# Statistics one tile further ahead of the normalisation in the first pass of two slot layers

## The chip, the cores and the metric

The kernel runs on all 8 cores of one Trainium2 chip, each core working on one of the 8 sequences of the batch. The metric is the device time of the slowest core in microseconds. The change is judged by the median of several executions.

## The reference

Per sequence, `x` has 4096 tokens of 1024 features. Four residual layers follow one another, each on a layer-normalised copy of `x`:

```python
x = x + attn_a(layernorm(x))      # softmax attention in windows
x = x + ffn(layernorm(x))         # slot layer, first time   (f1)
x = x + attn_b(layernorm(x))      # recurrent attention (RWKV kind)
x = x + ffn(layernorm(x))         # slot layer, second time  (f2)
```

The slot layer needs the whole sequence before it can give anything back:

```python
h = gelu(concat(x, slot_mean) @ w1 + b1)          # 512 features per token
logits = (h @ w2 + b2) / (abs(tau) + 0.1)         # 64 slots
alpha = softmax over the 8 largest logits, zero elsewhere
si = einsum('ts,td->sd', alpha, x) / alpha.sum(0) # 64 x 1024
S = GRU(si, slot_init); S = layernorm(S + attention among slots)
out = (alpha @ (S @ wvp + bvp)) @ wo + bo
```

The first pass of a slot layer computes `alpha` and the sums over all tokens that make `si`; only then come the small matrices of the GRU and the slots ("the middle").

## The kernel before

The four layers are four stages with a barrier between them. A stage writes its `x` to a tensor in HBM (`x1d`, `x3d`), and the next one reads it. A slot layer is `emit_ffn`, called once with `first=True` (f1, reading `x1d`) and once with `first=False` (f2, reading `x3d`). In the trace the tiles of both have names that begin with `f_`.

The tokens are 32 tiles of 128 rows, in 8 blocks of 4 tiles. The first pass is a software pipeline written out by hand: `around(b)` lists the operations ("tokens") of one block step, and `order` is that list for b = -2 to 8, with tokens left out whose tile or block does not exist (for LS, LR and LN also tiles 0 to 3, which an earlier stage has normalised). Every engine walks through the same `order` and takes its own kinds, in this order and no other:

- **LS g** (VectorE, lines 1311, 1312, 1314): two bn_stats over halves of the 128x1024 float32 tile g and one bn_aggr. It waits until the load of tile g has landed. Writes `mv[:, g % 2]`.
- **LR g** (GpSimd, lines 1503, 1507): variance plus epsilon, then the power -0.5, into `rs[:, g % 2]`; it waits for LS g. Behind each of the first LR tokens GpSimd issues one weight load (line 1511), five of them in f1 and eight in f2.
- **LN g** (VectorE, line 1320): subtract the mean and multiply by `rs`, float32 to bfloat16, 128x1024; waits for LR g.
- **LT g** (TensorE line 1048, ScalarE line 1256): eight transposes of the normalised tile, and the copy out of PSUM; waits for LN g.
- **GM b, oc** (TensorE line 1100, ScalarE line 1265): one quarter of `h` for block b, and its Gelu. GM b, 0 waits for the copy of the block's last tile.
- **LM b** (TensorE line 1111): the logits. **TA b** (VectorE lines 1328 to 1341): scaling, the 8 largest, and their removal. **EX b** (ScalarE, line 1274): the exponentials, with a table load. **TB b** (VectorE lines 1349 to 1356): `alpha` for the block.
- **AT b** (TensorE line 1078, VectorE line 1365): `alpha` transposed. **SI g** (TensorE lines 1121, 1126): the sums for `si`. **H b** (f1 only, b = 3, 4, 5): one third of the product of the initial slots with Whh, added by VectorE (lines 1373, 1376) to a bias that SyncE loads.

SyncE loads the tiles. At each LN g it issues `ldx(g + 4)` (line 1534), which waits until LN g is done, since `xt[g % 4]` has four places and tile g + 4 goes to that of tile g. So the path of one place is: LS g, LN g, the load of tile g + 4, LS g + 4. `mv` and `rs` have two places each.

Meanwhile the weight loads that GpSimd has issued run on another DMA queue: `Wslot<-fWhhT` and `Wslot<-fWihT_h`, `f_Wx<-...` and `Wslot<-fwq`, `fwk`.

For block b the names are: `n[0..3]` the tiles of block b + 1, `m0` the first tile of block b + 2. The texts below call them n0 to n3 and m0.

Of the kernel before, what the change touches and what calls it, by code (L numbers as in the profile page):

```python
# [277 lines left out]
def build(nc, sh):  # L278
# [586 lines left out]
    def emit_ffn(x_in, x_out, tag, first, bw_pre=None, nx=None):  # L865
# [81 lines left out]
        def around(b):  # L947
            n = [4 * (b + 1) + i for i in range(4)]
            c = [4 * (b - 1) + i for i in range(4)]
            m0 = 4 * (b + 2)  # L950
            return [
                ("GM", b, 0), ("LS", n[1]), ("LR", n[1]), ("TA", b - 1),
                ("GM", b, 1), ("LN", n[1]),
                ("EX", b - 1),
                ("LT", n[0]),
                ("GM", b, 2), ("LS", n[2]), ("LR", n[2]), ("TB", b - 1),
                ("LT", n[1]),
                ("GM", b, 3), ("LS", n[3]), ("LN", n[2]), ("LR", n[3]),
                ("LN", n[3]),
                ("LT", n[2]), ("LS", m0), ("LR", m0),  # L960
                ("AT", b - 1),
                ("SI", c[0]), ("SI", c[1]), ("SI", c[2]), ("SI", c[3]),
                ("LN", m0),
                ("H", b), ("LT", n[3]), ("LM", b),
            ]

        order = []
        for b in range(-2, NBLK + 1):
            for t in around(b):
                lim = 32 if t[0] in ("LS", "LR", "LN", "LT", "SI") else NBLK  # L970
                if t[0] == "H" and not (first and 3 <= b <= 5):
                    continue
                if t[0] in ("LS", "LR", "LN") and t[1] < 4:
                    continue
                if 0 <= t[1] < lim:
                    order.append(t)
# [1749 lines left out]
```

How the kernel before makes its waits and increments, by code:

```python
    def wait(self, eng, name, v=None):  # L154
        eng.wait_ge(self.sem[name], self.c[name] if v is None else v)
# [35 lines left out]
        def body(eng, en):  # L191
            for n in dma_sems:
                if snap[n]:
                    eng.wait_ge(self.sem[n], snap[n])
            if en == "sync":
                eng.sem_inc(sem, 1)
            else:
                eng.drain().then_inc(sem, 1)
            eng.wait_ge(sem, tgt)
# [25 lines left out]
    def wait_ge(self, eng, key):  # L225
        eng.wait_ge(self.sem, self.at[key])
# [225 lines left out]
        def pe(t):  # L452
            nx.ident.wait_ge(t, 0)
            def unit(u):
                i = uidx[u]
                ps = psF[i % 2]
                if i >= 2:
                    e_fe.wait_ge(t, units[i - 2])
                kind = u[0]
                if kind == "LT":
                    g = u[1]
                    e_nm.wait_ge(t, g)
                    pst = ps[:].bitcast(BF16)
                    for dc in range(NDC):
                        mm = t.transpose(pst[:, dc * 128:(dc + 1) * 128],
                                         htok[:, g % 4, dc * 128:(dc + 1) * 128],
                                         identb[:])
                elif kind == "OT":
                    b, tt = u[1], u[2]
                    if tt == 0:
                        e_on.wait_ge(t, (8 * b + 7, 1))
                    pst = ps[:].bitcast(BF16)
                    for dc in range(NDC):
                        mm = t.transpose(pst[:, dc * 128:(dc + 1) * 128],
```

## Time and profile before

| | |
|---|---|
| Time before, median of 3 executions | 2163.83 us (2163.83 to 2261.95) |
| Profiled execution, its own time | 2156.97 us |
| Its span on the slowest core (core 4) | 2155.4 us (the eight cores: 2148.5 to 2155.4) |
| TensorE, VectorE, ScalarE, GpSimd busy | 79%, 63%, 50%, 40% of the span |
| First pass of f1, first LS to last LN | 610.9 to 735.0 us |
| First pass of f2, first LS to last LN | 1932.6 to 2040.9 us |

The profile comes from one execution, which was 0.3% shorter than the median. The time before the span and after it is 1.6 us. All rows here are of core 4. In a timeline, the bracket behind an instruction tells how long its engine stood idle before it, and what released it.

### The profile page before, as it was taken

How to read it: one execution, taken by the hardware profiler on the slowest of the kernel's cores; microseconds unless marked ns; L12 is line 12 of the kernel's file. 1: busy time of each engine (PE TensorE's matmuls, PEld its weight loads, DVE VectorE, ACT ScalarE, POOL GpSimd, SP SyncE). 2: the span in 40 equal slices, each digit the busy share in tenths (PEclk: the TensorE clock that was granted, in tenths of full speed). 3: DMA queues.
4: the chain of work that ended last, by engine and by line, in shares of the span. 5: the costliest groups of instructions: out<-in, count | busy, mean ns of one | idle time of the engine just before them, and what ended most of it. 6: DMA issues, size and time to landing. Idle time of an engine off the chain costs nothing.

```text
span 2155.4 us, 43389 instructions; the slowest of 8 cores (2148.5 to 2155.4 us)
## 1 busy us (share of the span) xinstructions
PE 1697.6 (79%) x14748; PEld 968.4 (45%) x14918; DVE 1357.7 (63%) x2316; ACT 1071.5 (50%) x1707; POOL 872.6 (40%) x751
## 2 busy tenths in 40 slices
PE   5989989898876743678888888888888888867756
PEld 2444444444443422345555555555555555534431
DVE  5455656565356635567666777666777666757747
ACT  0266575766634502345565455565455565536520
POOL 3011111110032104268666678666678666643200
PEclk9999999999888955789999999999999999979965
DMA  9536555556279986301221211221211221159779
GB/s 188 112 70 152 144 116 135 113 140 145 89 187 270 288 125 128 110 30 40 79 71 58 79 50 60 79 69 59 80 46 64 80 69 40 40 144 325 203 252 332
DMA packets 95353, 262.17 MB, mean 122 GB/s; under 512 B 13952, under 2 KB 30337, under 8 KB 94756
## 3 DMA queue, kind: packets, MB, share of 16 engines
q1 hardware_dynamic: 52404, 176.89, 24.7%
q0 software_dynamic: 38128, 65.72, 17.2%
q10 hardware_dynamic: 4608, 16.78, 2.2%
q8 instruction: 127, 2.08, 0.4%
q14 instruction: 86, 0.70, 0.1%
HBM read 232.00 MB, written 80.48 MB: 145 GB/s over the span
## 4 chain that ended last, share of the span: by engine, by line
PE 47%; DVE 13%; issue 13%; POOL 12%; ACT 9%; DMA 3%; POOLq 1%; DVEq 1%; ACTq 0%; SPq 0%
PE bF L2022 11%; PE aF L486 5%; PE aF L527 5%; ACT Wslot L594 4%; PE aS L559 3%; POOL xout L1927 3%; PE bF L2032 3%; PE aO L542 2%; POOL htok L2598 2%; PE bF L2136 2%; POOL xout L1923 2%; POOL b_xx L2562 2%; PE f_F L1100 1%; PE bF L2008 1%; PE bB L1984 1%
## 5 line engine op out<-in xcount | busy, mean ns | idle before, releaser
L594 ACT ACTIVATE Wslot<-aS,cvals_s 128x1024 bf16<-128x1024 f32 (+1 forms) x352 | 299.8, 909 | 153.2 <-PE aS L559 152.5
L2022 PE MATMUL bF<-xout,Wslot 128*128 128x256 bf16 x2048 | 269.4, 291 | 21.8 <-ACT hfeat L2257 8.2
L1923 POOL TENSOR_TENSOR xout<-b_m,b_hf 128x1024 bf16<-128x1024 bf16 x128 | 250.2, 1966 | 63.9 <-DVE b_m L2399 63.8
L2022 PEld LDWEIGHTS bF<-xout,Wslot 128*128 128x128 bf16 x2048 | 204.8, 104 | 82.0 <-issue 46.3
L2399 DVE TENSOR_TENSOR b_m<-bB,b_xx 128x1024 bf16<-128x1024 f32 x128 | 155.4, 1215 | 55.2 <-PE bB L1984 53.0
L2257 ACT ACTIVATE hfeat<-bF 128x512 bf16<-128x512 f32 x128 | 76.2, 595 | 149.4 <-PE bF L2022 149.3
L2587 POOL TENSOR_TENSOR b_rk<-hfeat 128x1024 bf16<-128x1024 bf16 x32 | 69.7, 2177 | 191.9 <-ACT hfeat L2257 191.9
L559 PE MATMUL aS<-aQf,aKf 64*128 64x512 bf16 (+3 forms) x768 | 119.2, 341 | 31.4 <-ACT Wslot L594 26.8
L2136 PE MATMUL bF<-Wslot,b_ygT 128*128 128x512 bf16 x466 | 121.2, 398 | 14.9 <-issue 7.2
L542 PE MATMUL aO<-aVaug,Wslot 128*128 128x65 bf16 x2144 | 113.4, 198 | 17.9 <-DVE Wslot L677 17.6
L2032 PE MATMUL bF<-Wslot,xout 128*128 128x512 bf16 x480 | 115.0, 381 | 8.0 <-issue 3.9
L2368 DVE TENSOR_TENSOR xin<-bF,xin 128x512 f32<-128x512 f32 x64 | 44.0, 691 | 122.2 <-PE bF L1951 122.2
L542 PEld LDWEIGHTS aO<-aVaug,Wslot 128*128 128x128 bf16 x2144 | 85.2, 100 | 73.5 <-issue 67.9
L527 PE MATMUL aF<-Wslot,aOf 128*128 128x512 bf16 x473 | 111.7, 379 | 3.3 <-issue 1.1
L788 POOL TENSOR_SCALAR ave<-amv 128x1 f32<-128x1 f32 x36 | 9.3, 257 | 257.1 <-DVE amv L610 257.1
L2617 POOL TENSOR_TENSOR b_rstd<-b_gv,b_mhalf 128x16 f32<-128x16 f32 x32 | 104.8, 3275 | 4.8
L664 DVE TENSOR_TENSOR xout<-aF,xout 128x512 f32<-128x512 f32 x64 | 44.2, 691 | 82.1 <-PE aF L527 77.8
L2455 DVE TENSOR_TENSOR b_Pb<-bB,maskB_s 128x1024 bf16<-128x1024 f32 x64 | 76.7, 1220 | 24.2 <-PE bB L2071 24.2
L2420 DVE TENSOR_TENSOR_SCAN b_cib<-b_m,bF 128x512 f32<-128x512 bf16 x64 | 78.0, 1219 | 21.3 <-ACT bF L2271 21.3
L2313 ACT ACTIVATE xout<-bY 128x1024 f32<-128x1024 f32 x32 | 32.8, 1025 | 113.5 <-PE bY L2109 103.1
L640 DVE CAST aQf<-aF 128x512 bf16<-128x512 f32 x64 | 44.2, 690 | 63.7 <-PE aF L486 63.7
L2294 ACT ACTIVATE b_res<-b_cib,b_ALb 128x128 bf16<-128x128 f32 x256 | 81.0, 389 | 0.0
(362 smaller groups left out, 3770.2 us busy)
## 6 DMA issues: line engine op xcount, KB each, us to landing
xin<-x1d SPq DMA_DIRECT2D x64, 512.0 KB, 5.2
xin<-x SPq DMA_DIRECT2D x32, 512.0 KB, 5.6
xout<-x SPq DMA_DIRECT2D x32, 512.0 KB, 5.2
x1d<-xout SPq DMA_DIRECT2D x32, 512.0 KB, 3.2
x2d<-xin SPq DMA_DIRECT2D x32, 512.0 KB, 2.6
xin<-x2d SPq DMA_DIRECT2D x32, 512.0 KB, 3.3
x3d<-xin SPq DMA_DIRECT2D x32, 512.0 KB, 4.4
xin<-x3d SPq DMA_DIRECT2D x30, 512.0 KB, 8.8
```

The costliest lines, as they stand in the source:

```text
L486: mm = t.matmul(ps[:], w[:, dc, o * 128:(o + 1) * 128], hf[b % 2][:, dc, :], start=(dc == 0), stop=(dc == NDC - 1))
L527: mm = t.matmul(ps[:], Of[:, dc, tt * 128:(tt + 1) * 128], Wo[:, dc, h * 512:(h + 1) * 512], start=(dc == 0), stop=(dc == NDC - 1))
L542: mm = t.matmul(psO[par][:, qt * 65:qt * 65 + 65], prob(g)[:, kt, par * 512 + qt * 128: par * 512 + (qt + 1) * 128], Vaug[:, kt, 2 * p + p ...
L559: mm = t.matmul(psS[i % 2][:, par, 0:512 - qo], Kf[64 * par:64 * par + 64, p, k * 128:(k + 1) * 128], Qf[b % 2][64 * par:64 * par + 64, p, ...
L594: e_ex.inc(a.activation(Pk[:, :, qo:512], psS[i % 2][:, :, 0:512 - qo], AF.Exp, bias=cvals[:, 1:2], scale=0.125), s)
L1923: return eng.tensor_tensor(dst, mm[:].rearrange("p (a o q) -> p a o q", a=2, o=2), hf[n % 2][:, 2 * s:2 * s + 2, :].unsqueeze(1).broadcast_to(
L2022: mm = t.matmul(ps[:, o * 256:(o + 1) * 256], w[:, dc, oc * 128:(oc + 1) * 128], mixb[:, sl, dc, :], start=(dc == 0), stop=(dc == NDC - 1))
L2032: mm = t.matmul(ps[:], mixb[:, 0, dc, c * 128:(c + 1) * 128], Wv[:, dc, h * 512:(h + 1) * 512], start=(dc == 0), stop=(dc == NDC - 1))
L2136: t.matmul(ps[:], ygT[:, dc, c * 128:(c + 1) * 128], Wo[:, dc, h * 512:(h + 1) * 512], start=(dc == 0), stop=False)
L2294: ins = a.activation(res[2][:, oc, :], cv1[:, oc, :], AF.Exp, bias=ALb[:, oc, c:c + 1])
L2399: ins = v.tensor_tensor(m4, src.rearrange("p (a q) -> p a q", a=2), xx[:, 2 * s:2 * s + 2, :].rearrange("p a q -> p (a q)").unsqueeze(1).b ...
L2617: ins = gp.tensor_tensor(rstd[:], gv[:], mhalf[:, 0:1].broadcast_to([128, 16]), ALU.pow)
```

## The change

One list changes, the one in `around(b)`. It is the order in which VectorE, GpSimd and SyncE meet the LS, LR and LN tokens; the tokens of the other kinds stay where they are among each other.

```diff
             return [
-                ("GM", b, 0), ("LS", n[1]), ("LR", n[1]), ("TA", b - 1),
+                ("GM", b, 0), ("LS", n[2]), ("LR", n[2]), ("TA", b - 1),
                 ("GM", b, 1), ("LN", n[1]),
                 ("EX", b - 1),
                 ("LT", n[0]),
-                ("GM", b, 2), ("LS", n[2]), ("LR", n[2]), ("TB", b - 1),
+                ("GM", b, 2), ("LS", n[3]), ("LR", n[3]), ("TB", b - 1),
                 ("LT", n[1]),
-                ("GM", b, 3), ("LS", n[3]), ("LN", n[2]), ("LR", n[3]),
+                ("GM", b, 3), ("LN", n[2]), ("LS", m0), ("LR", m0),
                 ("LN", n[3]),
-                ("LT", n[2]), ("LS", m0), ("LR", m0),
+                ("LT", n[2]), ("LS", m0 + 1), ("LR", m0 + 1),
                 ("AT", b - 1),
                 ("SI", c[0]), ("SI", c[1]), ("SI", c[2]), ("SI", c[3]),
                 ("LN", m0),
                 ("H", b), ("LT", n[3]), ("LM", b),
             ]
```

So VectorE runs, per block step,

- before: LS n1, TA, LN n1, LS n2, TB, LS n3, LN n2, LN n3, LS m0, AT, LN m0;
- after: LS n2, TA, LN n1, LS n3, TB, LN n2, LS m0, LN n3, LS m0+1, AT, LN m0.

Each LS g stands ahead of LN g - 1. No instruction is added or taken away, and the buffers stay as they are.

## Rows read from the trace of the kernel before

**Rows 1.** The page: span, and busy time by engine.
```profile
span 2155.4 us, 43389 instructions; the slowest of 8 cores (2148.5 to 2155.4 us)
PE 1697.6 (79%) x14748; PEld 968.4 (45%) x14918; DVE 1357.7 (63%) x2316; ACT 1071.5 (50%) x1707; POOL 872.6 (40%) x751
```
**Rows 2.** Timeline of VectorE, one block step of f2 (start us, us, instruction, idle before).
```profile
1998.45 0.68 DVE L1311 BATCH_NORM_STATS2 f_bst<-xin 128x6 f32<-128x512 f32 x1
...
2002.43 0.80 DVE L1320 TENSOR_SCALAR htok<-xin,f_mv,f_rs 128x1024 bf16<-128x1024 f32 x1
2003.15 0.68 DVE L1311 BATCH_NORM_STATS2 f_bst<-xin 128x6 f32<-128x512 f32 x1
...
2006.10 0.69 DVE L1311 BATCH_NORM_STATS2 f_bst<-xin 128x6 f32<-128x512 f32 x1
...
2007.65 0.81 DVE L1320 TENSOR_SCALAR xout<-xin,f_mv,f_rs 128x1024 bf16<-128x1024 f32 x1
2009.37 0.81 DVE L1320 TENSOR_SCALAR xout<-xin,f_mv,f_rs 128x1024 bf16<-128x1024 f32 x1 [0.90 <-POOL f_rs L1507]
2010.10 0.69 DVE L1311 BATCH_NORM_STATS2 f_bst<-xin 128x6 f32<-128x512 f32 x1
...
2011.61 0.40 DVE L1365 COPY aT<-f_T 128x512 bf16<-128x512 bf16 x1
2012.90 0.81 DVE L1320 TENSOR_SCALAR htok<-xin,f_mv,f_rs 128x1024 bf16<-128x1024 f32 x1 [0.89 <-POOL f_rs L1507]
2013.63 0.69 DVE L1311 BATCH_NORM_STATS2 f_bst<-xin 128x6 f32<-128x512 f32 x1
```
**Rows 3.** Stretches of one block step: busy by engine, PEclk, DMA share, GB/s.
```profile
1984.98:2000.01 15.03, 11.57 (x108) 6.58 (x108) 12.31 (x42) 10.19 (x12) 3.49 (x8) 1.00 1.00 332
690.97:706.99 16.02, 13.90 (x118) 7.48 (x118) 13.30 (x44) 8.81 (x10) 4.71 (x9) 0.86 0.99 315
706.99:723.78 16.79, 13.53 (x119) 7.60 (x119) 13.35 (x43) 9.50 (x11) 4.65 (x9) 0.90 1.13 266
```
**Rows 4.** VectorE's waits in the first pass, f1 (first four), f2 (last three).
```profile
DVE aT L1373 <- DMA aT<-fbihc: 13.4, 1, 13.4
DVE f_htok L1320 <- POOL f_rs L1507: 8.5, 7, 3.2
DVE xout L1320 <- POOL f_rs L1507: 3.9, 4, 1.2
DVE htok L1320 <- POOL f_rs L1507: 3.2, 4, 0.9
...
DVE f_htok L1320 <- POOL f_rs L1507: 7.0, 7, 1.2
DVE htok L1320 <- POOL f_rs L1507: 3.9, 4, 1.2
DVE xout L1320 <- POOL f_rs L1507: 3.6, 4, 0.9
```
**Rows 5.** Tile xin, us from issue to landing: 640:675, 1968:2003, 2016:2030.
```profile
DMA to landing us min/median/max: 8.7/10.0/11.9
...
DMA to landing us min/median/max: 8.3/9.4/10.4
...
DMA to landing us min/median/max: 3.7/4.8/5.3
```
**Rows 6.** DMA issues (KB each, us to landing): window 1977:1978; then 1925:2070, GpSimd's.
```profile
xin<-x3d SPq DMA_DIRECT2D x1, 512.0 KB, 8.8
...
Wslot<-fwk POOLq DMA_DIRECT2D x1, 512.0 KB, 56.6
```
**Rows 7.** The first load that VectorE waits for, f1's timeline.
```profile
626.33 0.69 DVE L1311 BATCH_NORM_STATS2 f_bst<-xin 128x6 f32<-128x512 f32 x1 [0.46 <-DMA xin<-x1d]
```
**Rows 8.** Timeline of TensorE: the last wait for a normalised tile, f1 and f2.
```profile
733.82 0.61 PE L1048 MATMUL f_T<-identb_s,f_htok 128*128 128x128 bf16 x8 [2.60 <-DVE f_htok L1320]
...
2039.33 0.61 PE L1048 MATMUL f_T<-identb_s,f_htok 128*128 128x128 bf16 x8 [2.72 <-DVE f_htok L1320]
```

## Prediction

> **What bounds the kernel now.** I read the page first: TensorE is busy 79% of the span, VectorE 63% [rows 1]. That is an average over four stages, and the change touches only the first passes of f1 and f2, some 124 and 108 us. So the second view is the chain of waits inside these passes. There it runs over VectorE and GpSimd in nearly every block step, and TensorE's matmuls come in only at the ends and around the H tokens. The third view, VectorE's timeline, shows why [rows 2]. A block step of f2 starts at 1998.45 and the next at 2013.63: 15.18 us. In it VectorE stands idle twice, 0.90 us before LN n3 and 0.89 us before LN m0, and both times GpSimd's `rs` releases it, because the statistics of that very tile were finished just before. The remaining 13.39 us are work. In the same step TensorE has 11.57 us and ScalarE 10.19 us of busy time [rows 3], so neither forbids a step of 13.4 us. Over both passes VectorE waits for `rs` 8.5 + 3.9 + 3.2 = 15.6 us in f1 and 7.0 + 3.9 + 3.6 = 14.5 us in f2 [rows 4]. That is the prize: 30.1 us, 1.4% of the kernel.
>
> **The change, part by part.** Nothing is added or removed, so instruction counts and durations stay. The statistics move forward by one tile.
>
> *The wait for `rs`.* LN n3 now has LS m0 between it and its own LS, and LN m0 has LN n3, LS m0+1 and AT. An LS is 1.51 us from its start to the next instruction (2010.10 to 2011.61), and the waits are 0.9 us [rows 2]. All of them after the first tile go. GpSimd's LR moves with the LS, and its weight loads are issued behind the LR about a tile sooner. GpSimd has 3.49 us of work in a 15 us step [rows 3], so this costs nothing.
>
> *The wait for the load.* This is the other side of the same move. SyncE issues the load of tile g + 4 when LN g is done, and LS g + 4 is now earlier in VectorE's list, while LN g is where it was. From one block step [rows 2] I take the pieces: LS + TA 3.98 us (1998.45 to 2002.43), LN 0.72, LS + TB 2.95 (2003.15 to 2006.10), LS alone 1.5, AT with its gap 0.4, and an LN to its end 0.81. From the start of an LS to the end of the LN of the same tile lies, after the change:
>
> n2: LS n2 + TA 3.98, LN n1 0.72, LS n3 + TB 2.95, LN n2 0.81 = 8.46 us;
> n1: LS m0+1 + AT 1.9, LN m0 0.73, LS n2 + TA 3.98, LN n1 0.81 = 7.4 us;
> n3: 2.95 + 0.72 + 1.5 + 0.81 = 6.0 us; m0: 1.5 + 0.73 + 1.9 + 0.81 = 4.9 us.
>
> What is left of 13.39 us for the load is 4.9 us for n2, 6.0 for n1, 7.4 for n3 and 8.5 for m0. Before, n2 took 2.95 + 1.55 + 0.81 = 5.31 us and had 15.18 - 5.31 = 9.87 us for its load, the least of the four.
>
> And a load takes 8.7 to 11.9 us in f1 (median 10.0) and 8.3 to 10.4 us in f2 (median 9.4), as long as GpSimd's weight loads are running [rows 5]. Today that fits by a hair. Afterwards it doesn't fit for any place. So the idle time of 0.9 us twice is replaced by waits for `xin`. The place of n2 decides: one step lasts as long as its loop, 8.46 us plus the landing time plus 0.1 us of handover. The load that follows LN n2 landed in 8.8 us [rows 6], so a step takes 8.46 + 8.8 + 0.1 = 17.4 us: 2.2 us more than the 15.18 of today. If landing takes 8.3 us it is 16.9 (+1.7), if it takes 10.4 us it is 19.0 (+3.8) [rows 5]. I take 8.8, as it is the row of this very load. Behind the waiting LS on VectorE stand an LN and TA or TB, thus TensorE's transposes and ScalarE's exponentials, all of which have some 3 us of slack or more in a step.
>
> *How long this lasts.* In f2 the last weight load is issued at 1963.4 and lands 56.6 us later, at 2020 [rows 6]; from 2016 on a tile lands in 3.7 to 5.3 us [rows 5], within the 4.9 us or close to it. So the later steps of f2 get the full 1.8 us each. In f1 the DMA engines are taken (share 0.99 and 1.13) up to 723.78 [rows 3], nearly the whole pass.
>
> The sum for f1:
> start: +2.0. The load of tile 8 releases VectorE at 626.33 [rows 7], and will do so again, as it follows LN 4. But LN 7 now stands behind it, and with LN 7 the load of tile 11; LS 9 and LS 10 wait as well. An estimate between 0 and 4;
> two free steps: 2 x 2.2 = +4.4;
> the step up to H 3: +1.2, as three of its four waits fall before H. The wait of 13.4 us for the bias [rows 4] stays: SyncE issues it behind the load of LN m0 as now;
> the steps with H: they last 16.02 and 16.79 us today [rows 3], so 17.4 us is +1.4 and +0.6;
> tail: -2.6. No loads are needed at the end, and TensorE's last wait of 2.60 us for a normalised tile [rows 8] goes, since LN 30 has LS 31 behind it.
> Sum f1: 2.0 + 4.4 + 1.2 + 2.0 - 2.6 = +7.0.
>
> For f2: start +1.5 (the first loads land sooner there; 0 to 3); three steps with weights 3 x 2.2 = +6.6; the step in which the weights end +1.0; one free step -1.8; tail -2.3 (2.72 us of wait [rows 8], less what TensorE then needs). Sum +5.0.
>
> Together +12.0 us: the profiled execution's 2157.0 becomes 2169, and since that execution lay 6.9 us below the median, 2163.8 becomes 2176. It is +0.6%. A difference under 2% is about what a measurement of this kernel can't tell from no change.
>
> **Rivals.**
>
> *The loads land in time, and the change pays.* If a load took 4.9 us or less, as it does from 2016 on [rows 5], no LS would wait. All but about 5 of the 30.1 us would be saved, at the start and where ScalarE's exponentials hold VectorE anyway: 2164 - 25 = 2139. This ends on the other side, and it turns at a landing time of 13.39 + 1.79 - 8.46 - 0.1 = 6.6 us, at which a step lasts as long as today. Against it: with the weight loads running not one tile landed in under 8.3 us in the two long windows [rows 5], in 19 loads. For it: fewer tiles per us are asked for if VectorE waits, which could shorten each. The Trainium skill speaks for this rival: its page "DMA: Bandwidth & Descriptors", section "Anatomy of one DMA — SWDGE (gpsimd) path", fits a DMA as 2.0 us plus its bytes at 436 GB/s. By that figure a tile of 512 KB takes 3.2 us and the gain would be whole. The trace agrees only where nothing else runs (3.7 us), not in the steps that count.
>
> *The two cancel.* A load in about 7 us, or a start that costs nothing: 2158 to 2166. The minimum in the rows speaks against it; that loads would overlap less in places speaks for it.
>
> *The loads get in each other's way.* After the change the four loads of a step are issued within about 8 us (LN n1, then n2, n3 and m0 after 3.7, 5.9 and 8.3 us), where today they are spread over 10.5. If that lifts the n2 load to 10.4 us, the maximum in f2 [rows 5], the step costs +3.8 instead of +2.2. Over some nine steps that count this is about +14 more: 2190. For it: the maximum is reached today by loads issued shortly behind another. Against it: the n2 load is only the second of the four.
>
> *A bound elsewhere.* With 13.90 and 13.53 us of TensorE in the H steps [rows 3] a gain there would be cut off at about 14 us a step. It changes only the first rival, by 2 us.
>
> **How the numbers follow.** The forecast's mechanism (waits for `xin` outweigh the gain): 0.70, 2166 to 2194. Loads in time: 0.12, 2135 to 2155. Cancel: 0.10. In each other's way: 0.08, around 2190 to 2205. The predicted time is that of the likeliest, 2176. The range 2156 to 2194 leaves out the first rival and the upper part of the last, 0.18 together. Faster by over 2% would be under 2120.6, which is below even the full gain: 0.01. Slower by over 2% is above 2207, which needs landing times over 11 us throughout: 0.03. Within 2%: 0.96.
>
> **What would show each step right or wrong.** In the profile after:
> the waits of `f_htok`, `htok` and `xout` at line 1320 for `f_rs` fall from 30.1 us to under 6;
> the waits of `f_bst` at line 1311 for DMA `xin<-x1d` and `xin<-x3d`, 0.5 us today [rows 7], become some 35 to 45 us;
> a block step of f2 between 1970 and 2010 lasts 17.4 us, one after the weights' end 13.4 to 14 us;
> the landing times stay at 8.3 us or more under the weights. If the median falls under 7 us, the forecast is wrong in its main step, and the sign with it. If the steps last longer than 18.5 us, the bunching of loads was underrated. If the H steps or the wait for the bias (13.4 us) change by more than 2 us, the sum for f1 is wrong there. If another stage's length moves by over 2 us, the comparison has a part of which nothing is said here.

## The result, and the profile after

The changed kernel takes 2173.86 us (median of 6 executions) against 2166.23 us for the kernel before, run beside it. The ratio is 1.0034, with a 95% interval of 1.0018 to 1.005, so it is slower by 3.9 to 10.8 us, 7.4 at the middle. The forecast was +12.0 us. The profiled execution took 2171.2 us. Medians are over all executions, while the ratios leave out those in which the cores of a die ran at a lower clock than the others.

The page of the slowest core (core 7) after the change:

```profile
span 2169.7 us, 43559 instructions; the slowest of 8 cores (2154.9 to 2169.7 us)
PE 1723.7 (79%) x14918; PEld 968.8 (45%) x14918; DVE 1356.4 (63%) x2316; ACT 1071.8 (49%) x1707; POOL 873.8 (40%) x751
```

Nothing in the busy times tells of the change; VectorE has the same 2316 instructions as in [rows 1]. TensorE's 26 us more go with 170 matmul records that the trace of before lacks (it has as many weight loads, 14918). To compare like with like, all further rows are of core 4, as those of before. VectorE's waits in the changed kernel, for `f_rs` and for the loads of tiles, in f1 (first three) and in f2 (last):

```profile
DVE f_bst L1311 <- DMA xin<-x1d: 24.7, 12, 4.0
DVE aT L1373 <- DMA aT<-fbihc: 11.4, 1, 11.4
DVE f_htok L1320 <- POOL f_rs L1507: 1.7, 1, 1.7
...
DVE f_bst L1311 <- DMA xin<-x3d: 19.0, 10, 4.8
```

The 30.1 us of waits for `rs` [rows 4] have shrunk to 1.7, and 43.7 us of waits for tiles stand in their place, where there had been one of 0.5 us [rows 7]. VectorE's timeline shows the exchange inside one block step of f2, from the LS n2 ahead of TA (1969.97) over TA (1971.54) to the next TA (1989.49 us):

```profile
1969.97 0.69 DVE L1311 BATCH_NORM_STATS2 f_bst<-xin 128x6 f32<-128x512 f32 x1 [2.23 <-DMA xin<-x3d]
...
1971.54 0.48 DVE L1328 SCALAR_TENSOR_TENSOR f_lgt<-f_L,staub,b2s 128x256 f32<-128x256 f32 x1
...
1973.95 0.80 DVE L1320 TENSOR_SCALAR htok<-xin,f_mv,f_rs 128x1024 bf16<-128x1024 f32 x1
1974.68 0.68 DVE L1311 BATCH_NORM_STATS2 f_bst<-xin 128x6 f32<-128x512 f32 x1
...
1977.63 0.81 DVE L1320 TENSOR_SCALAR xout<-xin,f_mv,f_rs 128x1024 bf16<-128x1024 f32 x1
1978.35 0.69 DVE L1311 BATCH_NORM_STATS2 f_bst<-xin 128x6 f32<-128x512 f32 x1
...
1979.90 0.81 DVE L1320 TENSOR_SCALAR xout<-xin,f_mv,f_rs 128x1024 bf16<-128x1024 f32 x1
1983.93 0.69 DVE L1311 BATCH_NORM_STATS2 f_bst<-xin 128x6 f32<-128x512 f32 x1 [3.21 <-DMA xin<-x3d]
...
1985.44 0.40 DVE L1365 COPY aT<-f_T 128x512 bf16<-128x512 bf16 x1
1985.76 0.81 DVE L1320 TENSOR_SCALAR f_htok<-xin,f_mv,f_rs 128x1024 bf16<-128x1024 f32 x1
1987.92 0.69 DVE L1311 BATCH_NORM_STATS2 f_bst<-xin 128x6 f32<-128x512 f32 x1 [1.36 <-DMA xin<-x3d]
...
1989.49 0.48 DVE L1328 SCALAR_TENSOR_TENSOR f_lgt<-f_L,staub,b2s 128x256 f32<-128x256 f32 x1
```

No LN has a bracket any more; between the two TA the brackets are on LS m0+1 (3.21 us) and LS n2 (1.36 us), both released by a tile's DMA. The loop of n2 can be read off: LN n2 ends at 1978.44, the load issued then lands after 9.3 us (the first row below), and LS n2 of the next step starts at 1987.92. Further issues and landing times (min/median/max in 640:675, 1968:2003, 2003:2016), and last GpSimd's `wk` load of f2, issued at 1960.4:

```profile
xin<-x3d SPq DMA_DIRECT2D x1, 512.0 KB, 9.3
...
DMA to landing us min/median/max: 8.5/8.8/10.4
...
DMA to landing us min/median/max: 8.7/9.1/9.9
...
DMA to landing us min/median/max: 3.6/5.0/5.3
...
Wslot<-fwk POOLq DMA_DIRECT2D x1, 512.0 KB, 47.9
```

The tiles land a little sooner than before (medians 8.8 and 9.1 against 10.0 and 9.4, [rows 5]), but far from the 4.9 us that are left for the place of n2; from 2003 on they land in 5 us. Three block steps of f2, busy time by engine, then PEclk, DMA share and GB/s: two under the weight stream, one after it.

```profile
1971.54:1989.49 17.95, 13.45 (x108) 6.83 (x106) 12.55 (x42) 9.38 (x11) 4.02 (x8) 0.90 0.99 335
1989.49:2007.05 17.56, 12.31 (x103) 6.92 (x104) 12.55 (x42) 9.38 (x11) 4.02 (x8) 0.90 1.08 254
2007.05:2020.25 13.20, 8.60 (x82) 4.85 (x80) 12.38 (x43) 8.01 (x9) 4.02 (x8) 0.87 0.65 169
```

For both passes I took the starts of the eight TA tokens (line 1328) from each core's timeline and the median over the 8 cores of each distance, in us. "First" is from the first LS to TA 0; "pass" goes from there to the first instruction of the middle (line 1385). The layer between, from the middle of f1 to f2's first LS, is 1173.6 us before and 1174.0 after, and from the end of f2's pass to the end of the kernel 93.7 and 94.0, so nothing outside the two passes grew by more than half a us.

| | first | 0-1 | 1-2 | 2-3 | 3-4 | 4-5 | 5-6 | 6-7 | pass |
|---|---|---|---|---|---|---|---|---|---|
| f1 before | 20.5 | 15.3 | 15.2 | 29.5 | 16.0 | 16.8 | 13.3 | 10.7 | 145.7 |
| f1 after | 23.1 | 18.0 | 17.2 | 29.3 | 19.1 | 16.5 | 11.2 | 10.7 | 152.3 |
| f2 before | 19.0 | 17.8 | 15.2 | 15.5 | 15.2 | 15.6 | 13.3 | 10.5 | 129.6 |
| f2 after | 22.3 | 18.2 | 18.0 | 16.8 | 13.2 | 13.6 | 11.5 | 10.7 | 131.8 |

So f1 gets 6.6 us longer and f2 2.2 us, together 8.8, inside the interval of the timed difference. Columns 3-4, 4-5 and 5-6 of f2 show the gain that the change was capable of, the columns before them its price.

### The profile page after: what moved, and what is told of

Its sections match the earlier page's. It is cut to its first block, busy times and chain, and to the rows that moved or that the text cites. A ratio compares the mean times of both kernels' runs of the same rounds, so it can differ in the third digit from the quotient of the medians.

```text
span 2169.7 us, 43559 instructions; the slowest of 8 cores (2154.9 to 2169.7 us)
## 1 busy us (share of the span) xinstructions
PE 1723.7 (79%) x14918; PEld 968.8 (45%) x14918; DVE 1356.4 (63%) x2316; ACT 1071.8 (49%) x1707; POOL 873.8 (40%) x751
## 3 DMA queue, kind: packets, MB, share of 16 engines
q0 software_dynamic: 38128, 65.72, 16.7%
## 4 chain that ended last, share of the span: by engine, by line
PE 51%; DVE 12%; issue 10%; ACT 9%; DMA 9%; POOL 6%; POOLq 1%; DVEq 0%; ACTq 0%; SPq 0%
PE bF L2022 12%; PE aF L486 5%; PE aF L527 5%; PE bF L2136 5%; PE bF L2032 4%; ACT Wslot L594 4%; PE aS L559 3%; PE aO L542 3%; DMA xin<-x1d 3%; DMA Wslot<-aWq 2%; DMA xin<-x3d 2%; POOL htok L2598 2%; POOL xout L1923 2%; ACT b_vt L2264 1%; DVE b_m L2399 1%
## 5 line engine op out<-in xcount | busy, mean ns | idle before, releaser
L2136 PE MATMUL bF<-Wslot,b_ygT 128*128 128x512 bf16 x512 | 132.2, 405 | 6.9 <-ACT b_vt L2264 5.0
L542 PE MATMUL aO<-aVaug,Wslot 128*128 128x65 bf16 x2144 | 115.7, 200 | 17.1 <-DVE Wslot L677 16.8
L2032 PE MATMUL bF<-Wslot,xout 128*128 128x512 bf16 x512 | 121.8, 381 | 3.9 <-ACT b_ygT L2318 2.6
L527 PE MATMUL aF<-Wslot,aOf 128*128 128x512 bf16 x512 | 120.5, 381 | 0.2 <-DVE aOf L636 0.2
L664 DVE TENSOR_TENSOR xout<-aF,xout 128x512 f32<-128x512 f32 x64 | 44.2, 691 | 81.8 <-PE aF L527 78.9
L1100 PE MATMUL f_F<-hfeat,Wslot 128*128 128x512 bf16 x256 | 68.7, 422 | 22.7 <-DVE aT L1373 12.9
```

Source lines behind the costliest of these rows:

```text
L527: mm = t.matmul(ps[:], Of[:, dc, tt * 128:(tt + 1) * 128], Wo[:, dc, h * 512:(h + 1) * 512], start=(dc == 0), stop=(dc == NDC - 1))
L542: mm = t.matmul(psO[par][:, qt * 65:qt * 65 + 65], prob(g)[:, kt, par * 512 + qt * 128: par * 512 + (qt + 1) * 128], Vaug[:, kt, 2 * p + p ...
L2032: mm = t.matmul(ps[:], mixb[:, 0, dc, c * 128:(c + 1) * 128], Wv[:, dc, h * 512:(h + 1) * 512], start=(dc == 0), stop=(dc == NDC - 1))
L2136: t.matmul(ps[:], ygT[:, dc, c * 128:(c + 1) * 128], Wo[:, dc, h * 512:(h + 1) * 512], start=(dc == 0), stop=False)
```

## The experiments

The theory: the change trades one lead time for another. The tile's load needs 8.5 to 10 us while GpSimd's weight loads run, and with four places and the new order it gets 4.9 to 8.5. Rivals: the order itself is bad for VectorE or GpSimd; the loads hinder each other because they are issued closer together; the late gain is only a debt paid back.

**e1 and e2: the weight loads of f2 after the pass.** The same edit on the order of before (e1) and on the changed order (e2). In f2 the loop over `order` issues none of the `calls`, and after it stands:

```diff
+            for e, n, dst, src in calls:
+                e.inc(gp.dma_start(out=dst, in_=rows(src)), n)
```

> The order of before, but in f2 all eight weight loads are issued only after the last LR, so no weights move during f2's first pass. The end of the kernel comes later for it; only the block steps of f2's first pass are to be read. Both theories: tiles land in 3.5 to 5.5 us. Theory (two lead times decide, that of rs and that of the tile load): the block step stays at 15.2 us with its two waits of 0.9 us for rs. Rival (the order of before also had a hidden cost from the weight stream): the step gets shorter, under 14.7 us.

> The changed order, with f2's weight loads after the last LR as in e1. Theory (the change costs time only where a tile needs over 5 to 6 us to land): steps of 13.4 to 13.8 us from the first to the last, waits of f_bst for xin<-x3d under 3 us in all instead of some 20. Rival (the order itself is what makes the steps long, by VectorE or by GpSimd's earlier issues): steps of 17 us as in the changed kernel, whatever the tiles need.

Steps of f2, as in the table above:

| | first | 0-1 | 1-2 | 2-3 | 3-4 | 4-5 | 5-6 | 6-7 | pass |
|---|---|---|---|---|---|---|---|---|---|
| e1 | 19.0 | 17.8 | 15.2 | 15.4 | 15.2 | 15.5 | 13.3 | 10.3 | 129.2 |
| e2 | 19.0 | 16.0 | 13.5 | 13.6 | 13.6 | 13.8 | 11.5 | 10.7 | 119.1 |

Landing times in e2, window 1968:2003, and VectorE's only wait for a tile in f2's first pass:

```profile
DMA to landing us min/median/max: 3.5/4.0/5.1
...
DVE f_bst L1311 <- DMA xin<-x3d: 0.3, 1, 0.3
```

Each of the two traces is of one execution; seven of the eight cores have the same 119.1 us in e2. With the weights away, the order of before keeps its 15.2 us and all its waits for `rs` (14.4 us here), and the changed order runs at 13.5 us, the 13.39 us of VectorE's work that the prediction read from [rows 2]. The order costs nothing by itself, and the rival of a hidden cost in the order of before falls too. The same pass is 10.1 us shorter with it when a tile lands in 4 us, and 2.2 us longer when it takes 9. Both kernels as a whole are slower (2202.8 and 2193.4 us at the lowest), as the middle of f2 then waits for its weights (from the end of the pass to the end of the kernel 130.7 and 128.5 us instead of 93.7).

**e3 and e4: six places for tiles instead of four.** In f2 the weights load in the pass as before; in f1 the two new places lie where `wq` and `wk` go, so these two loads (512 KB each) are issued after LN 31. e3 and e4 have this in common, so their difference is the order alone. The tile of LS g, LN g and its load lies in `xp[(g - 4) % 6]`, and `ldx(g)` waits for LN g - 6:

```diff
+        xp = xt[0:4] + ([w0[:, 4096 + 2048 * i:6144 + 2048 * i].bitcast(F32)
+                         for i in range(2)] if first else xt[6:8])
...
-                if g >= 8:
-                    d_["LN"].wait_ge(s_, ("LN", g - 4))
+                if g >= 4 + NP:
+                    d_["LN"].wait_ge(s_, ("LN", g - NP))
```

> The order of before with six places for tiles instead of four in both layers (f1: the two places lie where wq and wk go, whose loads are issued after LN 31 instead of early). Theory: loads have more lead, but none was waited for, so the steps stay at 15.2 us and the total within 0.2% of before (2162 to 2170). Rival (deeper buffers pay by themselves): over 0.5% faster.

> The changed order with six places. An LS of n2 now has 4.9 + 2 x 3.35 = 11.6 us for its load. Theory: waits of f_bst for tile loads fall from 44 us to under 8, steps of f2 last 13.4 to 14 us throughout, f1's free steps as well and its H steps 14 to 16 us; the total falls by 15 to 22 us against before, ratio 0.990 to 0.993. Rival (the DMA engines have no more to give beside the weights, 512 KB each 3.35 us being 156 GB/s): landing times grow beyond 12 us and steps last 15 us or more, ratio 0.998 to 1.002.

| | first | 0-1 | 1-2 | 2-3 | 3-4 | 4-5 | 5-6 | 6-7 | pass |
|---|---|---|---|---|---|---|---|---|---|
| f1, e3 | 19.9 | 15.9 | 15.2 | 28.8 | 16.2 | 16.8 | 13.6 | 10.7 | 145.1 |
| f1, e4 | 19.1 | 15.8 | 13.9 | 28.2 | 14.6 | 15.5 | 12.4 | 10.7 | 137.6 |
| f2, e3 | 24.3 | 17.8 | 15.2 | 15.9 | 15.2 | 15.7 | 12.7 | 10.7 | 134.3 |
| f2, e4 | 23.4 | 16.0 | 13.5 | 13.6 | 13.6 | 13.8 | 11.5 | 10.7 | 123.2 |

e3 measured 2168.5 us, ratio 1.0017 (1.0007 to 1.0028): places alone bring nothing, and even cost a little. e4 measured 2150.1 us, ratio 0.9931 (0.9909 to 0.9952), so the change pays once the load has its lead. Between e3 and e4 f1's pass falls by 7.5 us and f2's by 11.1. In e4 the tiles land late, in the median no sooner than in the changed kernel (window 1968:2003), and the steps last 13.5 us all the same, with two waits for tiles in f2, 7.9 us of them at its start. With the 2.1 us of f1 that is 10.5 us of waits, where I had expected under 8. The landing times, and the waits in f2:

```profile
DMA to landing us min/median/max: 6.5/9.7/11.1
...
DVE f_bst L1315 <- DMA xin<-x3d: 8.4, 2, 7.9
```

That answers the rival of DMA engines that have no more to give, and with e2 it shows from both ends that it is lead against landing time that counts. The ratio is just past the upper edge of what was expected (0.993). What is missing lies in f2's "first" column, 4.4 us later than before in e4 and 5.3 in e3. On core 4 the cause is in the DMA issues: GM 0 needs `w2`, whose 64 KB now run beside four tiles (KB, us to landing), and TensorE waits for it.

```profile
f_w<-fw POOLq DMA_DIRECT2D x1, 64.0 KB, 13.6
...
1938.47 2.29 PE L1104 MATMUL f_F<-hfeat,Wslot 128*128 128x512 bf16 x5 [8.84 <-DMA f_w<-fw]
```

e3 shows it without any wait for a tile. Over its eight cores `w2` landed 8.2 to 13.9 us after the first LS and TA 0 began after 19.9 to 26.1 us, in the same order, and VectorE stood there waiting for the logits, 5.28 us on core 4:

```profile
1955.96 0.48 DVE L1332 SCALAR_TENSOR_TENSOR f_lgt<-f_L,staub,b2s 128x256 f32<-128x256 f32 x1 [5.28 <-PE f_L L1115]
```

In e4 a late tile adds to it: on cores 6 and 7 TA 0 follows at once on such a wait, of 7.5 and 8.4 us.

**e5: the changed order only in the last steps.** Four places, weights as before. From block step 5 on in f1 and from 4 on in f2 `around` gives the changed list; the step of the switch does LS n1, n2, n3, m0 and m0+1.

```diff
+            sw = 5 if first else 4
+            ain, aout = b > sw, b >= sw    # one tile ahead at entry, at exit
```

> Four places and the weight loads as before. The order of before in all steps but the last ones: the changed order from block step 4 on in f2 (where the weights are about to end) and from step 5 on in f1. Theory (the order pays where a tile lands in 5 us and costs where it takes 9): f2's steps from TA 4 on shorter by 1.8 to 2 us each, as in the changed kernel, those before as before; f2 5 us shorter in all, f1 0 to 2 us; total 2159 to 2162, ratio 0.9965 to 0.998. Rival (the gain of the late steps in the changed kernel only gives back what the early ones lost): no difference to before, ratio 0.999 to 1.001.

Measured: 2166.0 us, ratio 1.0011 (0.9984 to 1.0038), no gain; the passes last 147.5 us in f1 (before 145.7) and 129.0 in f2 (129.6), where I had expected f2 to be 5 us shorter. Its steps: f1 4-5 20.5 instead of 16.8 and 5-6 11.2 instead of 13.3; f2 3-4 16.8 instead of 15.2, then 13.4 and 11.9 instead of 15.6 and 13.3. The late steps do gain, but the step in which the lead is built up holds a fifth LS of 1.5 us, and in both layers also waits for tiles, as the weights were still on their way (first f1, then f2):

```profile
730.68 0.69 DVE L1319 BATCH_NORM_STATS2 f_bst<-xin 128x6 f32<-128x512 f32 x1 [2.13 <-DMA xin<-x1d]
...
2015.13 0.69 DVE L1319 BATCH_NORM_STATS2 f_bst<-xin 128x6 f32<-128x512 f32 x1 [0.78 <-DMA xin<-x3d]
...
2018.87 0.69 DVE L1319 BATCH_NORM_STATS2 f_bst<-xin 128x6 f32<-128x512 f32 x1 [1.11 <-DMA xin<-x3d]
```

The cores tell the two apart. On cores 6 and 7, whose weights had landed 80.9 and 78.9 us after the pass began, no tile was waited for and the step with five LS lasted 14.8 and 14.9 us, less than the 15.2 of before. On cores 0 to 4, with 86 to 89 us, it lasted 16.8 to 18.7. So in f2 the loss in that step is the waits for tiles, not the fifth LS, which the waits for `rs` that go make up for. The switch came too early for the weights.

My expectation had left the fifth LS out. It is also in the changed kernel, ahead of TA 0, and the 5-6 column has one LS less in return. That it costs nothing at the start as such is seen in e2, where "first" stays at 19.0 us and VectorE, done early, waits for the logits:

```profile
1960.71 0.48 DVE L1328 SCALAR_TENSOR_TENSOR f_lgt<-f_L,staub,b2s 128x256 f32<-128x256 f32 x1 [4.45 <-PE f_L L1111]
```

The rival as it was put (the late gain is only debt paid back) named about the right total for e5. As a mechanism it can hold for that 1.5 us and not for the 1.8 us of every other free step, as e2 shows, where no step gets longer by more than 0.4 us and the pass is 10.1 us shorter.

**e6: five places.** `NP = 5` in e4's edit. The last four tiles of f2 are then added to wrong places in the final output, which touches nothing in the first pass.

> The changed order with five places in both layers. One more place adds 3.35 us of lead, so an LS of n2 has 8.3 us for a load of some 9 us. Theory: steps under the weights last 13.9 to 14.6 us, between those of four places (17 to 18) and of six (13.5), and the total is within 3 us of e4's. Rival (what e4 gained came from elsewhere, such as the later loads of wq and wk in f1): steps over 16 us in f2, where those loads are as in the changed kernel.

Measured: 2148.7 us, ratio 0.9923 (0.9908 to 0.9939). f1's steps 0-1 and 1-2 last 14.2 and 14.0 us, f2's 1-2 and 2-3 both 14.2, then 13.4; the passes 138.1 and 123.2 us are those of e4. Core 4's waits for tiles are 3.8 us in f1 and 8.7 in f2. It is the middle point of the series four, five, six places: 18.0, 14.2, 13.5 us for step 1-2 of f2, where `wq` and `wk` load as in the changed kernel. One place was missing.

**e7: six places, lead built up by degrees in f2.**

```diff
+            up = {} if first else {4: [8], 5: [9], 6: [10, 11], 7: [12, 13]}
...
+                    for g in up.get(tok[1], [tok[1] + NP]):
```

> The changed order with six places as in e4, but in f2 the lead is built up by degrees: tiles 8 and 9 are asked for after LN 4 and LN 5 instead of at once, then two tiles each after LN 6 and LN 7. In e4 the first four loads of f2 ran beside the small load of w2, which the first GM waits for (13.6 us to landing), and TA 0 began 23.4 us after the pass did, against 19.0 before. Theory: TA 0 in f2 at 19 to 21 us again, f2 some 3 us shorter than in e4, ratio to before 0.991 to 0.993. Rival (the late start is due to the tile loads, not to w2): TA 0 stays over 22 us.

The lowest of its times is 2145.9 us; there is no ratio. TA 0 of f2 came at 22.6 us, as the rival said, and the pass lasted 121.6 us, 1.6 less than in e4 and not 3. But the theory had half of it: `w2` landed in 5.6 us again, and GM 0 began 6.7 us after the first LS, as in the kernel before. Now tile 8 was asked for late, and VectorE waited for it instead:

```profile
1946.51 0.69 DVE L1315 BATCH_NORM_STATS2 f_bst<-xout 128x6 f32<-128x512 f32 x1 [5.57 <-DMA xout<-x3d]
```

**e8, e9, e10: the bias of the H tokens loaded at the start.** One more edit of SyncE's list, in e8 on top of e7, in e9 alone on the kernel before, in e10 on top of e4:

```diff
+            if first:
+                for i in range(2):
+                    e_hl[i].inc(s_.dma_start(
+                        out=hst[i],
+                        in_=dram["fbihc"][:, i * 512:(i + 1) * 512]), i)
...
                 elif tok[0] == "H":
                     j = hs_i[tok]
-                    if j == 0:
-                        for i in range(2):
-                            ...
```

> e7, and in f1 SyncE loads the bias of the H tokens at the start of the pass instead of behind LN m0 of block step 3, where VectorE waited 11 to 14 us for it in every kernel so far. Theory: that wait goes and nothing takes its place, the step with H 3 lasts 16 to 18 us instead of 28; ratio to before 0.985 to 0.988. Rival (the stall gave the DMA engines time to bring tiles and weights): steps after it get longer by waits for tiles or for fWihT, and the total gains under 5 us over e7.

> The kernel before, order and four places unchanged, with e8's early load of the H bias alone in f1. Theory: the wait of 13.4 us goes as in e8; the step with H 3 lasts 16 to 18 us instead of 29.5, but TA 0 comes later by up to 4 us, and tiles, whose loads now lack the pause, may land too late for the 9.9 us of lead; f1 6 to 10 us shorter, ratio 0.995 to 0.998. Rival (e8's gain over e4 needs the six places): f1 shorter by under 4 us, ratio over 0.998.

> e8 without the gradual build-up in f2: changed order, six places at once in f2 as in e4, early H bias. Theory (both starts of f2 cost the same, one by the late first GM, one by waits for tiles): f2 within 2 us of e8, ratio to before 0.987 to 0.990. Rival: the build-up gains 3 us or more, ratio over 0.9905.

| | f1 first | f1 2-3 | f1 pass | f2 pass | us, lowest | ratio (interval) |
|---|---|---|---|---|---|---|
| e8 | 23.2 | 14.6 | 128.8 | 122.0 | 2139.6 | 0.9885 (0.9864 to 0.9906) |
| e9 | 22.1 | 16.7 | 135.1 | 129.2 | 2149.4 | 0.9934 (0.9911 to 0.9957) |
| e10 | 24.7 | 14.6 | 129.4 | 124.2 | 2141.4 | 0.9877 (0.983 to 0.9925) |

The wait for the bias (13.4 us before [rows 4]) is gone in all three, and step 2-3 falls from 28 or 29.5 us to under 17. In e9 no tile came late after it, which I had thought possible. The starts are later than before by 1.6 to 4.2 us, and by 4.4 and 5.6 in e8 and e10 against e7 and e4: with the bias issued ahead of the first tiles VectorE waits 6.8 us for a tile there in e8, against 1.3 in e7. The two steps behind H 3 grow as well, from 14.6 and 15.5 us in e7 to 15.5 and 17.8 in e8, where the profile puts 4.07 us to the store of H's result:

```profile
706.50 0.42 DVE L1369 COPY aT<-f_T 128x512 bf16<-128x512 bf16 x1 [4.07 <-DMA ghd<-aT]
```

So e8's rival is right in that the steps behind get longer, though not by the waits for tiles or weights that it named. f1 still gets 8.8 us shorter than in e7. e8's ratio lies just outside what was expected (up to 0.988), and e9 gained more than expected (10.6 us in f1, not 6 to 10).

e8 and e10 differ by 2.2 us in f2 and by nothing that the ratios can tell, so the build-up by degrees is worth little. Both beat the kernel before by 1.15% and 1.23%. The bias alone gave 0.66% (e9) and the change with enough places 0.69% (e4); the sum of the two is within the intervals, and no finer division can be read from them.

## Why the prediction was right, and where a term was off

*The trade of waits.* Foretold: waits for `rs` from 30.1 us to under 6, waits for tiles to 35 to 45. Measured on core 4: 1.7 and 43.7.

*The loop of n2.* Foretold: 8.46 us from LS n2 to the end of LN n2, plus landing, plus 0.1. Measured: LS n2 starts at 1969.97, LN n2 ends at 1978.44, which is 8.47; the landing took 9.3 us instead of 8.8; the step lasted 17.95 us instead of 17.4. The four steps of the forecast that count under the weights, without a start or an H token in them (f1 0-1 and 1-2, f2 1-2 and 2-3), took 18.0, 17.2, 18.0 and 16.8 us; foretold were 16.9 to 19.0, by the landing time. After the weights the steps took 13.2 and 13.6, foretold 13.4 to 14.

*The sign and the size.* Foretold +12.0 us; the timed difference is +7.4, the two passes +8.8. That the predicted 2176 us lies only 2 us from the measured 2173.86 is in part luck, as the kernel before took 2166.2 us beside it, not the 2163.8 that I added to. Term by term (medians of single steps, so they don't add up exactly to the pass):

| term | foretold | measured |
|---|---|---|
| f1 start | +2.0 (0 to 4) | +2.6 |
| f1 two free steps | +4.4 | +4.7 |
| f1 step to H 3 | +1.2 | -0.2 |
| f1 steps with H | +1.4, +0.6 | +3.1, -0.3 |
| f1 tail | -2.6 | -2.1 |
| f2 start | +1.5 (0 to 3) | +3.3 |
| f2 three steps under the weights | +6.6 | +4.5 |
| f2 step in which the weights end | +1.0 | -2.0 |
| f2 free step, tail | -1.8, -2.3 | -2.0, -1.6 |

f1's sum was right (+7.0 against +6.6 for the pass), but by terms that cancel. By the prediction's own sign, a change of over 2 us in an H step, the first of the H steps (+3.1) was wrong. In the step to H 3 the bias load was issued 1.8 us later after TA 2 than before (core 4, 15.9 against 14.1 us), as it stands behind LN m0, and landed in 10.8 instead of 12.9 us. So it landed at the same place in the step, VectorE's wait shrank from 13.4 to 11.4 us, and the tiles' waits vanished in it. I had let the two add up. That the load was quicker because the tiles ahead of it in the queue came less densely is a reading. In the step after H 3 the load of one tile took 11.5 us, not 8.8; the two waits of that step:

```profile
705.61 0.69 DVE L1311 BATCH_NORM_STATS2 f_bst<-xin 128x6 f32<-128x512 f32 x1 [2.95 <-DMA xin<-x1d]
...
712.07 0.69 DVE L1311 BATCH_NORM_STATS2 f_bst<-xin 128x6 f32<-128x512 f32 x1 [3.23 <-DMA xin<-x1d]
```

*The term that failed* is f2's, +5.0 against +2.2, and in it the question "how long this lasts". I had read the end of the weight stream from the trace of before (landing at 2020, 87 us after the pass began) and counted steps up to it as if it stood still in steps. It is neither bound to steps nor fixed in time. The last weight load was issued at 1960.4 and landed 47.9 us later, at 2008.3, which is 75.5 us after the pass began. While VectorE's steps grew, the stream went on, and even ended earlier. So step 3-4, priced at +1.0, was already a free one at -2.0: 3.0 us. Another 2.1 us are in the three steps before. (The start and the tail, 1.8 and 0.7 us dearer than foretold, hid part of the two.) Step 0-1 lasted 17.8 us before, not the 15.2 from which I counted, so it could only grow by 0.4 to the 18.2 us of the loop; and 2-3 got the stream's end, +1.3.

What moves that end is seen in the queues' bytes, from the first LS to the landing of `wk` on core 4 (q0 is GpSimd's queue, q1 SyncE's; packets, MB, share). First before (87.5 us), then the changed kernel (75.5), then e4 (92.5):

```profile
q0 software_dynamic: 5776, 13.70, 56.7%
q1 hardware_dynamic: 3765, 12.15, 41.1%
...
q0 software_dynamic: 5776, 13.70, 63.8%
q1 hardware_dynamic: 3099, 9.75, 37.0%
...
q0 software_dynamic: 5776, 13.70, 52.0%
q1 hardware_dynamic: 4176, 13.64, 43.5%
```

The weights are the same 13.70 MB each time, and both queues together moved 297, 312 and 297 GB/s. What differs is how many MB of tiles went in between. Over the eight cores the end came after 85 to 90 us before, 75 to 78 in the changed kernel and 86 to 96 in e4, which issues the weights in the changed order too, so the order of the issues isn't what made it early. The waiting VectorE asked for fewer tiles, and that let the weights finish sooner: a loss that ended itself. No run changes the tiles' rate alone, so this is well supported rather than isolated.

*The start of f2* cost twice what I took, just above my bound (+3.3, bound 3). VectorE waits ahead of TA 0 for tiles there, 4.85, 0.33 and 0.61 us on core 4, and 10.7 us in four waits on core 7, where TA 0 came latest (25.5 us). The fifth LS stands behind these waits; with early tiles it costs nothing there, as e2 showed. I had put a price on the start and on the tail without seeing that an LS moves from the one to the other.

*The rivals.* "The loads land in time" would have been right in its condition, as e2 shows (4.0 us to landing, 0.3 us of waits). Its price was too high for f2: 10.1 us gained there, not the 14.5 less a little. By the Trainium skill, page "DMA: Bandwidth & Descriptors", section "Anatomy of one DMA — SWDGE (gpsimd) path", whose fit is for loads that GpSimd issues, a tile of 512 KB would take an estimated 3.2 us. The trace comes near when the tiles, which SyncE issues, are alone (3.5 us at the least in e2) and is about three times that beside the weights (medians 8.8 to 10.0). "The loads get in each other's way" fell: the medians were 8.8 and 9.1 us, not over 10.4. With six places, and so more of them in flight, there is something in it: 10.0 and 9.7 us in e4 (the same two windows), and 12.3 in e7's f2:

```profile
DMA to landing us min/median/max: 11.2/12.3/13.7
```

There the lead covers it, and the steps stay at 13.5 us.

## What to carry to other kernels

An order that computes something earlier takes the lead from whatever feeds it. So beside the wait that goes, write down for each buffer the loop from use to free to load to use, and compare what is left with the landing time in the stretch in question, with all other traffic running. When the two nearly meet, ask for one more buffer together with the new order; here the fifth place turned a loss of 0.34% into a gain of 0.77% (e6, whose last four tiles of output are wrong; e4, whose output is whole, gained 0.69%), while six places without the new order gained nothing. And when a slow stretch is bounded by another stream, count its end in bytes that both have to move, not in steps.

## What the runs showed of the hardware

The landing time of a 512 KB tile beside GpSimd's weight loads did not follow the rate of the tiles alone. In f2 it was 9.4 us with a step of 15.2 us, 9.1 with one of 17.6, and with one of 13.5 us 9.7 in e4 and 12.3 in e7 (medians, core 4); without the weights it was 4.0 us at 13.5.

The time at which the weights of f2 had all landed went with the bytes of both queues together: 25.95 MB in 87.5 us, 23.53 in 75.5 and 27.44 in 92.5 (before, changed kernel, e4; core 4).

A load of 64 KB took 13.6 us beside four tile loads at the start of f2 (e4) and 5.6 us when two tiles were issued ahead of it (e7). In e4 it landed later than the first three of those tiles, which took 5.2 to 7.7 us, so being small did not help it.
